# A graph encoder of two layers: the maxima turned twelve rows at a time, the rows of the graph layer weighted a batch sooner

## The chip, the cores and the metric
One core of a Trainium2 chip runs the whole program in one launch. The metric is device time in microseconds. The kernel before took 1255.19 us (median of three runs, 1252.16 to 1256.42).

The engines have their own in-order queues and meet only at semaphores: PE (TensorE) multiplies and transposes into PSUM, DVE (VectorE) and ACT (ScalarE) work on PSUM and SBUF, POOL (GpSimd) on SBUF, and SP issues nearly all DMAs.

## The reference, cut to what matters
`x` is 16 batches of 512 nodes by 128 channels, `adj` is 16 matrices of 512 by 512, zeros and ones here.

```python
# layer 0: attention with 8 heads of 16, a value matrix for each relation
scores = einsum('bhid,bhjd->bhij', q, k) / sqrt(16)
attn = softmax(scores, axis=-1)
for r in range(4): out += einsum('bhij,bhjd->bhid', attn * (adj == r), v[r])
x = ln(src + out @ Wo + bo); x = ln(x + gelu(x @ W1 + b1) @ W2 + b2)
# layer 1: two graph attention layers, then a feed-forward, all float32
def gat(h, W, a):
    Wh = h @ W
    e = leaky_relu(Wh @ a[:128] + (Wh @ a[128:]).T, 0.2)
    return softmax(where(adj > 0, e, -9e15), axis=1) @ Wh
h = gat(gat(x, W1, a1), W2, a2); h = ln(x + h)
out = ln(h + relu(h @ w_ff1 + b_ff1) @ w_ff2 + b_ff2)
```

## The kernel before, in words
Three stages follow one another, each a loop over the 16 batches written out as one queue per engine: the attention (up to about 760 us of the span), its feed-forward tail (to about 905 us), and the graph stage (`gat_encoder`, to the end). The attention exists twice in the program; the second form (`general`) is passed over when `adj` holds only zeros and ones.

**Attention.** A step handles one batch in eight units: `u // 4` is a group `g` of four heads, `u % 4` a chunk of 128 columns. q and k are each split into three bf16 parts, which lie in 96 rows (`KROWS`) of `q_stack` and `k_stack`. `natural` (L796) makes scores in natural order in `nat_ps`, and DVE takes the largest of each row (`take_nat`, L561). `split_max` (L569 to L576) splits the negated maxima of a group into three bf16 parts in `max_part`, 128 rows x 4 chunks x 4 heads x 3 parts. `turn_max` (L762) transposes them, one transpose of three columns for each head and chunk: 16 per group, with one semaphore step after the last. They land in rows 96 to 98 of the same `nat_ps`. ACT (L425) and DVE (L582) copy two heads each into rows 96 to 98 of `q_stack`, and since those rows of `k_stack` hold ones, `scores` (L809) makes the scores with the maxima subtracted, ready for the exponential (L453). The next `natural` waits for both copies, as it writes over `nat_ps`. `turn_max` stands in PE's queue in units 3 (group 1 of this batch) and 7 (group 0 of the next). DVE multiplies half of the probabilities by the mask (L592), POOL the other half (L342). Beside the turn in unit 7, POOL runs `split_rest` (L333) for the batch after next.

**Graph stage.** For batch n and layer l: `weigh` (L1658) multiplies the rows by the weights (its product for layer 1 comes from `gather_first`); ACT copies it out (`take_uv`, `take_wh`); `spread` (L1667) broadcasts one column over all partitions; ACT scales that (`take_rows`, L1566); DVE adds and takes the leaky maximum in four chunks (`join_add`, L1770), adds the mask and takes the row maximum in four chunks (`join_mask`, L1780, two operands in SBUF), and negates the maxima (L1785); ACT takes four exponentials (`exps`, L1574); DVE inverts the sums (`invert`, L1791); POOL scales the rows (`scale_wh`, L1501); PE multiplies (`gather_first`, L1676; `gather_second`, L1691). After layer 1 DVE takes the statistics (`measure_first`, L1040 and L1045), POOL adds epsilon (L1053) and raises to the power -0.5 (L1055, `take_root`), DVE normalises (`apply_first`, L1061), PE turns the result (`turn_z`, L1711), then `ff_first` (L1720) and `ff_second` (L1730), and a second normalisation. `weigh` and `gather_first` write the same bank, so each waits until ACT has copied the other's product.

A step `b` works on several batches: layer 0 of `b + 2`, layer 1 of `b + 1`, the end of layer 1 of `b`, the feed-forward of `b - 1`, the last normalisation of `b - 2`. The order on each engine is written out by hand. On DVE it is:

```python
measure_last(b-2); join_add(b+2, 0); invert(b, 1); join_mask(b+2, 0)
apply_last(b-2); join_add(b+1, 1); join_mask(b+1, 1, chunks 0 to 2)
measure_first(b); join_mask(b+1, 1, chunk 3); invert(b+2, 0); apply_first(b)
```

PE has weigh(b+2), turn_z(b-1), spread(b+2, 0), gather_first(b+1), half of ff_first(b-1), spread(b+1, 1), the other half, gather_second(b), ff_second(b-1). ACT starts a step with take_uv, take_wh and take_rows of b+2 and ends it with exps(b+2, 0) and exps(b+1, 1). SP loads rows and masks one or two steps ahead. A ramp written out by hand, interleaved with the last batches of the tail, comes before the first step.

Of the kernel before, what the change touches and what calls it, by code (L numbers as in the profile page):

```python
# [12 lines left out]
P = 128  # L13
HEADS = 8
# [12 lines left out]
STACK = KROWS + MROWS  # L27
# [26 lines left out]
def attention(nc, B, x, adj, weights, attn_dram, neg_dram, part_dram, consts, ahead, flag, general):  # L54
# [24 lines left out]
    with phase(nc) as (ctx, sems):  # L79
# [49 lines left out]
        max_ps = nat_ps[KROWS:STACK, :, :].rearrange("p a n -> p (a n)").bitcast(BF16).rearrange("p (h n) -> p h n", h=HPG)  # L129
        miscb = misc[:].bitcast(BF16)  # L130

        zeroed, made = sem("zeroed"), sem("made")
# [168 lines left out]
        def _(pool):  # L301
            if not general:
                make_identities(nc, pool, consts, zeroed, made)
            for p in range(2):
# [84 lines left out]
        def _(act):  # L389
            nc.scalar.dma_start(wv[:], Wv[0:NV].rearrange("r p n -> p r n")).then_inc(wv_in, 16)  # L390
            nc.scalar.dma_start(bv_rows[:], bv[0:NV].partition_broadcast(P)).then_inc(wv_in, 16)
            nc.scalar.dma_start(wo[:], Wo).then_inc(wv_in, 16)

# [28 lines left out]
            def take_max(n, p, g):  # L422

                act.wait_ge(max_turned, n * HG + g + 1)
                nc.scalar.activation(q_stack[p][KROWS:STACK, g * HPG:g * HPG + 2, :], max_ps[:, 0:2, :],  # L425
                                     ACT.Copy).then_inc(max_ready, 1)
# [109 lines left out]
        def _(dve):  # L536
            for p in range(2):
                nc.vector.memset(k_stack[p][KROWS:STACK, :, :], 1.0).then_inc(stack_ones, 1)
# [40 lines left out]
            def take_max(n, p, g):  # L579

                dve.wait_ge(max_turned, n * HG + g + 1)
                nc.vector.tensor_copy(q_stack[p][KROWS:STACK, g * HPG + 2:(g + 1) * HPG, :],  # L582
                                      max_ps[:, 2:4, :]).then_inc(max2_ready, 1)
# [149 lines left out]
        def _(pe):  # L733
# [24 lines left out]
            def turn_max(n, g):  # L758
                pe.wait_ge(max_parts, n * HG + g + 1)
                for h in range(HPG):  # L760
                    for c in range(CH):
                        last = nc.tensor.transpose(max_ps[:, h, c * P:(c + 1) * P], max_part[:, c, h, :], ident_b[:])  # L762
                last.then_inc(max_turned, 1)
# [569 lines left out]
def gat_encoder(nc, ctx, sems, B, h_dram, neg_dram, weights, out, consts, tail_ps, tail_sems):  # L1333
# [160 lines left out]
    def gpsimd(pool):  # L1494
# [43 lines left out]
    def scalar(act):  # L1538
# [59 lines left out]
        yield  # L1598
        take_uv(0, 1, 0)
        take_rows(0, 1)  # L1600
        take_wh(0, 1, 0)
        exps(1, 0, 1)
        exps(0, 1, 0)
        act.wait_ge(bias_ready, 1)

        def step(b, p, f1=True, f2=True, b1=True, b2=True, b3=True):
            if b2:
                take_uv(b + 2, 0, p)
                take_wh(b + 2, 0, p)
                take_rows(b + 2, 0)  # L1610
# [11 lines left out]
            if b2:  # L1622
                exps(b + 2, 0, p)
            if b1:
                exps(b + 1, 1, 1 - p)
# [5 lines left out]
    def tensor(pe):  # L1631
# [71 lines left out]
        yield  # L1703
        gather_first(0, 2)
        spread(0, 1, 0)
        pe.wait_ge(w_in, 16 * 8)
# [15 lines left out]
        def ff_second(n):  # L1722

            pe.wait_ge(relu_ready, (n + 1) * FC)
            if not (isinstance(n, int) and n == 0):
                pe.wait_ge(z2_ready, n)
            for i in range(CH):
# [4 lines left out]
            last.then_inc(y_done, 1)  # L1732

        def step(b, p, f1=True, f2=True, b1=True, b2=True, b3=True):
            if b2:
                weigh(b + 2, p)
            if f1:
                turn_z(b - 1)
            if b2:
                spread(b + 2, 0, p)  # L1740
# [8 lines left out]
            gather_second(b)  # L1749
            if f1:  # L1750
                ff_second(b - 1)
# [6 lines left out]
    def vector(dve):  # L1758
# [4 lines left out]
        def join_add(n, l, p):  # L1763

            dve.wait_ge(a02_ready[l], n + 1)
            dve.wait_ge(uv_ready[l], n + 1)
            if not (isinstance(n, int) and n < 2):
                dve.wait_ge(exp_done[l], (n - 1) * CH)
            for c in range(CH):
                nc.vector.scalar_tensor_tensor(out=tm[l][:, p, c, :], in0=a_ps[l][:], scalar=uv[l][:, p, c, 1:2],  # L1770
                                               in1=a02[l][:], op0=ALU.add, op1=ALU.max).then_inc(joined[l], 1)
# [42 lines left out]
        join_add(1, 0, 1)  # L1814
        invert(0, 0)
        yield
# [5 lines left out]
        def step(b, p, f1=True, f2=True, b1=True, b2=True, b3=True):  # L1822
# [63 lines left out]
def program(nc, inputs, out):  # L1886
# [12 lines left out]
    with ExitStack() as ctx:  # L1899
        consts = {}  # L1900
        for name, dt, width in (("ident_f", F32, P), ("ident_b", BF16, P), ("dist_max", F32, 1), ("neg_half", F32, CH)):
# [35 lines left out]
```

## Time and profile before
The profiled execution took 1253.08 us, of which 1251.3 us are the span from the first to the last instruction.

| engine | busy, us | share of the span |
|---|---|---|
| PE | 1116.9 | 89% |
| DVE | 969.0 | 77% |
| ACT | 746.4 | 60% |
| POOL | 624.5 | 50% |

A share over the whole span is a mean over three stages with different limits, so the stages have to be read one by one: which engine stands idle, and which instruction ends its wait. Lines (L762) are those of the listing above. A normalisation's lines are helpers' lines, shared by all normalisations; the tile's name tells them apart. Matmul ends are modelled: the distance from one start to the next is the better measure of cost.

### The profile page before, as it was taken

To read this page: it belongs to the slowest core of one execution; us is meant where nothing else is said; L and a number is where in the kernel's file an instruction comes from. 1 tells how busy PE (TensorE), PEld (TensorE's weight loads), DVE (VectorE), ACT (ScalarE), POOL (GpSimd) and SP (SyncE) were. 2 spreads that over 40 slices of the span, in tenths; PEclk is the share of its full clock that TensorE was granted. 3 is DMA by queue.
4 is the path that set the end of the run, shared out by engine and by line. 5 is a ranking of instruction groups with operands and counts; after the bars stand their busy time and mean duration, and the time that the engine had idled before them with its cause. 6 is when DMAs were issued, how large, how long until landed. Compare 5 with 4: busy or idle time off the path is not lost. (4 is left out here: it accounts for less than half of the span.)

```text
span 1251.3 us, 23712 instructions
## 1 busy us (share of the span) xinstructions
PE 1116.9 (89%) x7370; PEld 601.1 (48%) x7370; DVE 969.0 (77%) x2180; ACT 746.4 (60%) x1113; POOL 624.5 (50%) x455
## 2 busy tenths in 40 slices
PE   4889999999999999999999995999948999999985
PEld 1223333323333333333333323777847878788774
DVE  4778888887888888888888883555468988988962
ACT  2566676667667567666666653555546656656651
POOL 3456656655566565656666523555212444334442
PEclk7899999999999999999999997999978999999998
DMA  6425434542552652544454212222322233332210
GB/s 165 109 74 115 93 99 95 101 107 77 124 110 72 121 92 86 107 92 102 90 102 103 52 60 79 70 90 92 119 84 95 84 102 93 99 101 85 84 51 26
DMA packets 88379, 115.83 MB, mean 93 GB/s; under 512 B 9857, under 2 KB 61441, under 8 KB 88321
## 3 DMA queue, kind: packets, MB, share of 16 engines
q1 hardware_dynamic: 87280, 114.40, 36.8%
q10 hardware_dynamic: 1040, 0.72, 0.3%
q8 instruction: 28, 0.46, 0.2%
q14 instruction: 31, 0.25, 0.1%
HBM read 81.54 MB, written 33.55 MB: 92 GB/s over the span
## 5 line engine op out<-in xcount | busy, mean ns | idle before, releaser
L561 DVE TENSOR_REDUCE row_max_f<-nat_ps_f 128x1 f32<-128x512 f32 x512 | 326.9, 682 | 76.5 <-PE nat_ps_f L796 74.6
L342 POOL TENSOR_TENSOR masked_f<-probs_f,maskT_f 128x1024 f32<-128x1024 f32 x123 | 261.9, 2129 | 242.9 <-DVE masked_f L592 109.3
L453 ACT ACTIVATE probs_f<-st_ps_f 128x1024 f32<-128x1024 f32 x256 | 251.2, 1023 | 82.0 <-PE st_ps_f L809 80.8
L796 PE MATMUL nat_ps_f<-k_stack_f,q_stack_f 96*128 96x512 bf16 x512 | 167.0, 391 | 38.3 <-DVE row_max_f L561 19.1
L592 DVE TENSOR_TENSOR masked_f<-probs_f,maskT_f 128x1024 f32<-128x1024 f32 x123 | 164.5, 1338 | 0.5
L827 PE MATMUL out_ps_f<-masked_f,v_stat_f 128*32 128x512 f32 x1024 | 141.7, 603 | 0.5 <-DVE masked_f L603 0.5
L796 PEld LDWEIGHTS nat_ps_f<-k_stack_f,q_stack_f 96*128 96x128 bf16 x512 | 40.3, 98 | 209.8 <-DVE row_max_f L561 143.9
L827 PE MATMUL out_ps_f<-probs_f,v_stat_f 128*32 128x512 f32 x1024 | 136.4, 604 | 0.5
L809 PE MATMUL st_ps_f<-q_stack_f,k_stack_f 99*128 99x512 bf16 x512 | 134.4, 381 | 0.4
L1574 ACT ACTIVATE g_E<-g_tm,g_neg_top 128x512 f32<-128x512 f32 x128 | 90.7, 710 | 66.2 <-DVE g_neg_top L1785 66.2
L1770 DVE SCALAR_TENSOR_TENSOR g_tm<-t_ff_ps,g_uv,g_a 128x512 f32<-128x512 f32 x128 | 87.1, 742 | 26.4 <-ACT g_a L1566 26.4
L323 POOL TENSOR_SCALAR adj_is_f<-adj_in_f 128x512 bf16<-128x512 int32 x64 | 95.5, 1493 | 4.9 <-DMA adj_in_f<-in_adj 4.9
L1780 DVE CUSTOM_DVE_ANT_0 g_tm<-g_tm,g_neg 128x512 f32<-128x512 f32 x128 | 95.7, 792 | 0.3 <-issue 0.2
L809 PEld LDWEIGHTS st_ps_f<-q_stack_f,k_stack_f 99*128 99x128 bf16 x512 | 47.5, 97 | 61.1 <-issue 13.8
L1265 PE MATMUL t_ff_ps<-t_yT,t_w 128*128 128x512 f32 x128 | 60.4, 617 | 10.2 <-issue 9.2
L1501 POOL TENSOR_TENSOR g_whs<-g_wh,g_inv_sums 128x520 f32<-128x520 f32 (+1 forms) x32 | 37.6, 1176 | 55.6 <-DVE g_inv_sums L1791 34.4
L1255 PE MATMUL t_y_ps<-t_w,t_gT 128*128 128x128 f32 x512 | 65.1, 275 | 0.0
L1691 PE MATMUL t_z_ps<-g_whs,g_E 128*128 128x128 f32 x512 | 65.0, 275 | 0.0
L1730 PE MATMUL t_y_ps<-g_w_ff,g_rT 128*128 128x128 f32 x512 | 65.0, 275 | 0.0
L1676 PE MATMUL t_ff_ps<-g_whs,g_E 128*128 128x130 f32 x512 | 64.7, 287 | 0.0
L1691 PEld LDWEIGHTS t_z_ps<-g_whs,g_E 128*128 128x128 f32 x512 | 62.2, 192 | 4.3 <-issue 4.3
L1053 POOL TENSOR_SCALAR var_g<-mean_var_g 128x4 f32<-128x4 f32 x32 | 10.5, 327 | 107.5 <-DVE mean_var_g L1045 107.5
(164 smaller groups left out, 1899.7 us busy)
## 6 DMA issues: line engine op xcount, KB each, us to landing
adj_in_f<-in_adj SPq DMA_DIRECT2D x16, 1024.0 KB, 5.2
g_neg<-neg SPq DMA_DIRECT2D x32, 512.0 KB, 3.5
part<-qk_part_f SPq DMA_DIRECT2D x16, 768.0 KB, 3.3
q_stack_f<-part SPq DMA_DIRECT2D x90, 128.0 KB, 4.2
k_stack_f<-part SPq DMA_DIRECT2D x90, 128.0 KB, 6.8
neg<-neg_out_f SPq DMA_DIRECT2D x16, 512.0 KB, 8.2
x_in_f<-in_x SPq DMA_DIRECT2D x16, 256.0 KB, 2.8
attn<-attn_sb_f SPq DMA_DIRECT2D x16, 256.0 KB, 2.0
```

The costliest lines, as they stand in the source:

```text
L323: nc.gpsimd.tensor_scalar(adj_is[:, rows], adj_in[:, rows], value, None, op).then_inc(adj_cast, 1)
L342: nc.gpsimd.tensor_tensor(masked[:, u % 2, 2:4, :], probs[:, u % 2, 2:4, :], maskT[p][:, 0, u % CH, :].rearrange("p (a n) -> p a n", a=1). ...
L453: nc.scalar.activation(probs[:, u % 2, 2 * pair:2 * pair + 2, :], st_ps[:, 2 * pair:2 * pair + 2, :], ACT.Exp, scale=SCALE).then_inc(exp_d ...
L561: nc.vector.tensor_reduce(row_max[:, g, k // 2, c:c + 1], nat_ps[:, j, :], AX_X, ALU.max).then_inc(nat_used, 1)
L592: nc.vector.tensor_tensor(masked[:, slot, 2 * pair:2 * pair + 2, :], probs[:, u % 2, 2 * pair:2 * pair + 2, :], maskT[p][:, r, u % CH, :]. ...
L796: nc.tensor.matmul(nat_ps[:, j, :], q_stack[p][0:KROWS, h, c * P:(c + 1) * P], k_stack[p][0:KROWS, h, :], start=True, stop=True).then_inc( ...
L809: last = nc.tensor.matmul(st_ps[:, 2 * pair + i, :], k_stack[p][0:STACK, h, jc * P:(jc + 1) * P], q_stack[p][0:STACK, h, :], start=True, s ...
L827: done = nc.tensor.matmul(out_ps[32 * i:32 * i + 32, :], v_stat[p][:, jc, t, g * HPG + i, :], src[:, i, :], start=(jc == 0 and t == 0), st ...
L1574: nc.scalar.activation(E[l][:, c, :], tm[l][:, p, c, :], ACT.Exp, bias=neg_top[l][:, p, c:c + 1], accum_out=sums[l][:, c:c + 1]).then_inc( ...
L1691: last = nc.tensor.matmul(o_ps[:, i, :], E[1][:, c, i * P:(i + 1) * P], whs[1][:, c, :], start=False, stop=(c == CH - 1))
L1770: nc.vector.scalar_tensor_tensor(out=tm[l][:, p, c, :], in0=a_ps[l][:], scalar=uv[l][:, p, c, 1:2], in1=a02[l][:], op0=ALU.add, op1=ALU.ma ...
L1780: nc.vector.tensor_tensor_reduce(out=tm[l][:, p, c, :], in0=tm[l][:, p, c, :], in1=neg[l][:, c, :], scale=1.0, scalar=LOWEST, op0=ALU.add, ...
```

## The change
Two parts. In the attention, `turn_max` transposes all four heads of a chunk at once: twelve columns, four transposes, done twice into the two banks of `nat_ps`, 8 in place of 16. Rows 96 to 107 of `q_stack` then hold the maxima of all four heads for every head, and rows 96 to 107 of `k_stack` hold ones only in the three rows of a head's own (`make_own_rows` on POOL, copied into the stacks by DVE and ACT at the start, in place of two memsets by DVE). ACT and DVE each read one bank, with the twelve rows repeated for two heads.

In the graph stage, PE's `weigh` and `spread` of layer 0 move a step ahead, behind gather_second and into the middle of ff_second; ACT's three copies follow them, behind exps of b+2; on DVE invert(b+2, 0) and measure_first move ahead by one mask chunk, so that two chunks stand between the statistics and apply_first; on POOL scale_wh(b+2, 0) moves ahead of the root. The ramp is reordered to fit.

```diff
-STACK = KROWS + MROWS
+STACK = KROWS + HPG * MROWS
...
-        max_ps = nat_ps[KROWS:STACK, :, :].rearrange("p a n -> p (a n)").bitcast(BF16).rearrange("p (h n) -> p h n", h=HPG)
+        max_ps = nat_ps[KROWS:STACK, :, 0:N // 2].bitcast(BF16)
+        own_rows = consts["own"][KROWS:STACK, :].rearrange("p (h a) -> p h a", a=1).broadcast_to([STACK - KROWS, HEADS, N])
...
+            nc.scalar.activation(k_stack[1][KROWS:STACK, :, :], own_rows, ACT.Copy).then_inc(stack_ones, 1)
...
-                nc.scalar.activation(q_stack[p][KROWS:STACK, g * HPG:g * HPG + 2, :], max_ps[:, 0:2, :],
-                                     ACT.Copy).then_inc(max_ready, 1)
+                nc.scalar.activation(q_stack[p][KROWS:STACK, g * HPG:g * HPG + 2, :],
+                                     max_ps[:, 0:1, :].broadcast_to([HPG * MROWS, 2, N]), ACT.Copy).then_inc(max_ready, 1)
...
-            for p in range(2):
-                nc.vector.memset(k_stack[p][KROWS:STACK, :, :], 1.0).then_inc(stack_ones, 1)
+            nc.vector.tensor_copy(k_stack[0][KROWS:STACK, :, :], own_rows).then_inc(stack_ones, 1)
...
-                                      max_ps[:, 2:4, :]).then_inc(max2_ready, 1)
+                                      max_ps[:, 1:2, :].broadcast_to([HPG * MROWS, 2, N])).then_inc(max2_ready, 1)
...
-                for h in range(HPG):
+                for half in range(2):
                     for c in range(CH):
-                        last = nc.tensor.transpose(max_ps[:, h, c * P:(c + 1) * P], max_part[:, c, h, :], ident_b[:])
+                        last = nc.tensor.transpose(max_ps[:, half, c * P:(c + 1) * P], max_part[:, c].rearrange("p h s -> p (h s)"),
+                                                   ident_b[:])
...
+def make_own_rows(nc, pool, own, own_made):
+    view = own[:].rearrange("p (g h) -> p g h", g=HG)
+    nc.gpsimd.memset(own[:], 1.0).then_inc(own_made, 1)
+    pool.wait_ge(own_made, 1)
+    nc.gpsimd.affine_select(out=view, in_=view, compare_op=ALU.is_ge, fill=0.0, base=-KROWS,
+                            pattern=[[0, HG], [-MROWS, HPG]], channel_multiplier=1).then_inc(own_made, 1)
+    pool.wait_ge(own_made, 2)
+    nc.gpsimd.affine_select(out=view, in_=view, compare_op=ALU.is_ge, fill=0.0, base=KROWS + MROWS - 1,
+                            pattern=[[0, HG], [MROWS, HPG]], channel_multiplier=-1).then_inc(own_made, 1)
...
-            norm1.take_root(pool, b)
             if b2:
                 scale_wh(b + 2, 0, p)
+            norm1.take_root(pool, b)
...
         exps(0, 0, 0)
-        yield
         take_uv(0, 1, 0)
         take_rows(0, 1)
         take_wh(0, 1, 0)
+        yield
         exps(1, 0, 1)
+        take_uv(2, 0, 0)
+        take_wh(2, 0, 0)
+        take_rows(2, 0)
         exps(0, 1, 0)
...
-            if b2:
-                take_uv(b + 2, 0, p)
-                take_wh(b + 2, 0, p)
-                take_rows(b + 2, 0)
...
             if b2:
                 exps(b + 2, 0, p)
+            if b3:
+                take_uv(b + 3, 0, 1 - p)
+                take_wh(b + 3, 0, 1 - p)
+                take_rows(b + 3, 0)
             if b1:
                 exps(b + 1, 1, 1 - p)
...
         weigh(1, 1)
         spread(1, 0, 1)
-        yield
         gather_first(0, 2)
         spread(0, 1, 0)
+        weigh(2, 0)
+        yield
+        spread(2, 0, 0)
...
-            if b2:
-                weigh(b + 2, p)
             if f1:
                 turn_z(b - 1)
-            if b2:
-                spread(b + 2, 0, p)
...
             gather_second(b)
+            if b3:
+                weigh(b + 3, 1 - p)
             if f1:
-                ff_second(b - 1)
+                ff_second(b - 1, range(0, 2))
+            if b3:
+                spread(b + 3, 0, 1 - p)
+            if f1:
+                ff_second(b - 1, range(2, CH))
...
-        join_add(1, 0, 1)
+        join_add(1, 0, 1, range(0, 2))
         invert(0, 0)
+        join_add(1, 0, 1, range(2, CH))
...
-                join_mask(b + 1, 1, 1 - p, range(0, CH - 1))
+                join_mask(b + 1, 1, 1 - p, range(0, 2))
+            if b2:
+                invert(b + 2, 0)
             measure_first(b)
             if b1:
-                join_mask(b + 1, 1, 1 - p, range(CH - 1, CH))
-            if b2:
-                invert(b + 2, 0)
+                join_mask(b + 1, 1, 1 - p, range(2, CH))
             apply_first(b)
```

## Rows read from the trace of the kernel before

**Rows 1.** Windows: busy time by engine, clock; attention loop, then graph loop
```profile
380.00:430.00 50.00, 46.71 (x309) 17.45 (x304) 42.40 (x67) 33.51 (x40) 29.98 (x16) 1.00 0.44 94
...
1080.00:1130.00 50.00, 46.41 (x336) 38.87 (x336) 43.87 (x138) 33.19 (x76) 20.12 (x22) 1.00 0.31 94
```

**Rows 2.** Groups by line and shape: count, busy and mean, idle before, releaser
```profile
L762 PE MATMUL nat_ps_f<-ident_b,max_part_f 128*3 128x128 bf16 x512 | 33.8, 219 | 16.6 <-DVE max_part_f L576 16.6
...
L333 POOL TENSOR_TENSOR qk_part_f<-qk_rest_f,qk_part_f 128x1024 bf16<-128x1024 f32 x15 | 32.0, 2131 | 19.4 <-ACT qk_part_f L407 19.4
...
L1574 ACT ACTIVATE g_E<-g_tm,g_neg_top 128x512 f32<-128x512 f32 x128 | 90.7, 710 | 66.2 <-DVE g_neg_top L1785 66.2
```

**Rows 3.** Timeline, two turns of the maxima: start, length, engine, idle before
```profile
401.43 0.89 PE L762 MATMUL nat_ps_f<-ident_b,max_part_f 128*3 128x128 bf16 x13 [0.66 <-DVE max_part_f L576]
...
402.52 1.02 ACT L425 ACTIVATE q_stack_f<-nat_ps_f 3x1024 bf16<-3x1024 bf16 x1 [0.69 <-PE nat_ps_f L762]
...
402.52 0.70 DVE L582 COPY q_stack_f<-nat_ps_f 3x1024 bf16<-3x1024 bf16 x1 [1.15 <-PE nat_ps_f L762]
...
405.89 0.39 PE L796 MATMUL nat_ps_f<-k_stack_f,q_stack_f 96*128 96x512 bf16 x1 [0.65 <-DVE row_max_f L561]
...
401.90 2.13 POOL L333 TENSOR_TENSOR qk_part_f<-qk_rest_f,qk_part_f 128x1024 bf16<-128x1024 f32 x1 [1.23 <-ACT qk_part_f L407]
...
403.25 1.87 DVE L592 TENSOR_TENSOR masked_f<-probs_f,maskT_f 128x1024 f32<-128x1024 f32 x1
...
425.79 1.21 DVE L592 TENSOR_TENSOR masked_f<-probs_f,maskT_f 128x1024 f32<-128x1024 f32 x1
```

**Rows 4.** Waits of VectorE in the graph stage: total, times, longest
```profile
DVE g_z L1061 <- POOL inv_g L1055: 21.0, 19, 1.6
...
DVE g_tm L1770 <- ACT g_a L1566: 15.5, 15, 3.0
```

**Rows 5.** Timeline of VectorE, one step of the graph loop
```profile
1043.59 1.36 DVE L1061 TENSOR_SCALAR g_z<-t_z_ps,mean_var_g,inv_g 128x128 f32<-128x128 f32 x4 [0.95 <-POOL inv_g L1055]
...
1047.01 2.73 DVE L1770 SCALAR_TENSOR_TENSOR g_tm<-t_ff_ps,g_uv,g_a 128x512 f32<-128x512 f32 x4 [0.72 <-ACT g_a L1566]
...
1050.33 1.52 DVE L1780 CUSTOM_DVE_ANT_0 g_tm<-g_tm,g_neg 128x512 f32<-128x512 f32 x1
...
1058.46 0.68 DVE L1780 CUSTOM_DVE_ANT_0 g_tm<-g_tm,g_neg 128x512 f32<-128x512 f32 x1
...
1059.08 0.88 DVE L1040 BATCH_NORM_STATS2 stats_g<-t_z_ps 128x6 f32<-128x128 f32 x4
...
1060.11 0.38 DVE L1045 BATCH_NORM_AGGREGATE mean_var_g<-stats_g 128x2 f32<-128x6 f32 x4 [0.15 <-DVE stats_g L1040]
...
1062.46 1.37 DVE L1061 TENSOR_SCALAR g_z<-t_z_ps,mean_var_g,inv_g 128x128 f32<-128x128 f32 x4 [0.96 <-POOL inv_g L1055]
```

**Rows 6.** Timeline of GpSimd: the root beside a mask chunk, twice
```profile
1060.68 0.57 POOL L1053 TENSOR_SCALAR var_g<-mean_var_g 128x4 f32<-128x4 f32 x1 [3.31 <-DVE mean_var_g L1045]
...
1022.87 1.34 POOL L1055 TENSOR_TENSOR inv_g<-var_g,g_neg_half 128x4 f32<-128x4 f32 x1
```

**Rows 7.** Timeline of TensorE: turns of z in the graph loop
```profile
1045.01 0.66 PE L1711 MATMUL t_z_ps<-ident_f,g_z 128*128 128x128 f32 x4 [1.20 <-DVE g_z L1061]
...
1063.88 0.66 PE L1711 MATMUL t_z_ps<-ident_f,g_z 128*128 128x128 f32 x4 [1.07 <-DVE g_z L1061]
...
1196.14 0.66 PE L1711 MATMUL t_z_ps<-ident_f,g_z 128*128 128x128 f32 x4 [1.72 <-DVE g_z L1061]
```

**Rows 8.** Timeline of TensorE: the ramp before the graph loop
```profile
916.05 5.54 PE L1676 MATMUL t_ff_ps<-g_whs,g_E 128*128 128x130 f32 x32
...
933.32 1.11 PE L1667 MATMUL t_ff_ps<-ident_f,g_uv 128*128 128x128 f32 x4 [8.40 <-ACT g_uv L1554]
...
950.35 1.12 PE L1711 MATMUL t_z_ps<-ident_f,g_z 128*128 128x128 f32 x4 [5.29 <-DVE g_z L1061]
```

**Rows 9.** Timeline of the start: ScalarE
```profile
6.05 0.60 ACT L396 ACTIVATE xT_f<-misc_f 128x512 f32<-128x512 f32 x1 [2.47 <-PE misc_f L738]
```

More of the change, by code:

```diff
@@ L128, in attention @@
         misc = bank("misc")
-        max_ps = nat_ps[KROWS:STACK, :, :].rearrange("p a n -> p (a n)").bitcast(BF16).rearrange("p (h n) -> p h n", h=HPG)
+        max_ps = nat_ps[KROWS:STACK, :, 0:N // 2].bitcast(BF16)
         miscb = misc[:].bitcast(BF16)
-        zeroed, made = sem("zeroed"), sem("made")
+        own_rows = consts["own"][KROWS:STACK, :].rearrange("p (h a) -> p h a", a=1).broadcast_to([STACK - KROWS, HEADS, N])
+        zeroed, made, own_made = sem("zeroed"), sem("made"), sem("own_made")
         first_rest, first_part1 = sem("first_rest"), sem("first_part1")
@@ L303, in _ @@
                 make_identities(nc, pool, consts, zeroed, made)
+                make_own_rows(nc, pool, consts["own"], own_made)
             for p in range(2):
@@ L392, in _ @@
             nc.scalar.dma_start(wo[:], Wo).then_inc(wv_in, 16)
+            if not general:
+                act.wait_ge(own_made, 3)
+            nc.scalar.activation(k_stack[1][KROWS:STACK, :, :], own_rows, ACT.Copy).then_inc(stack_ones, 1)
             def take_x(n):
@@ L536, in _ @@
         def _(dve):
-            for p in range(2):
-                nc.vector.memset(k_stack[p][KROWS:STACK, :, :], 1.0).then_inc(stack_ones, 1)
+            if not general:
+                dve.wait_ge(own_made, 3)
+            nc.vector.tensor_copy(k_stack[0][KROWS:STACK, :, :], own_rows).then_inc(stack_ones, 1)
             if not general:
@@ L1720, in ff_first, with ff_second @@
                 nc.tensor.matmul(f_ps[f % 2][:], w_ff1_sb[:, f * P:(f + 1) * P], yT[:], start=True, stop=True).then_inc(ff_done, 1)
[L1722 to L1727, printed above, removed]
+        def ff_second(n, chunks=range(CH)):
+            if 0 in chunks:
+                pe.wait_ge(relu_ready, (n + 1) * FC)
+                if not (isinstance(n, int) and n == 0):
+                    pe.wait_ge(z2_ready, n)
+            for i in chunks:
                 nc.tensor.matmul(y_ps[:, i, :], yT_b[:, i * P:(i + 1) * P], ident_f[:], start=True, stop=False, is_transpose=True)
@@ L1731, in ff_second @@
                                             start=False, stop=(f == FC - 1))
-            last.then_inc(y_done, 1)
+            if CH - 1 in chunks:
+                last.then_inc(y_done, 1)
         def step(b, p, f1=True, f2=True, b1=True, b2=True, b3=True):
-            if b2:
-                weigh(b + 2, p)
             if f1:
                 turn_z(b - 1)
-            if b2:
-                spread(b + 2, 0, p)
             if b1:
@@ L1761, in vector, with join_add @@
         yield
[L1763 to L1769, printed above, removed]
+        def join_add(n, l, p, chunks=range(CH)):
+            if 0 in chunks:
+                dve.wait_ge(a02_ready[l], n + 1)
+                dve.wait_ge(uv_ready[l], n + 1)
+                if not (isinstance(n, int) and n < 2):
+                    dve.wait_ge(exp_done[l], (n - 1) * CH)
+            for c in chunks:
                 nc.vector.scalar_tensor_tensor(out=tm[l][:, p, c, :], in0=a_ps[l][:], scalar=uv[l][:, p, c, 1:2],
@@ L1900, in program @@
         consts = {}
-        for name, dt, width in (("ident_f", F32, P), ("ident_b", BF16, P), ("dist_max", F32, 1), ("neg_half", F32, CH)):
+        for name, dt, width in (("ident_f", F32, P), ("ident_b", BF16, P), ("dist_max", F32, 1), ("neg_half", F32, CH),
+                                ("own", F32, HEADS)):
             consts[name] = ctx.enter_context(nc.sbuf_tensor(name, [P, width], dt))
```

## The prediction
> **What bounds the kernel now.** I read the windows first, to split the span into stages. In the attention loop PE is busy for 46.7 of 50 us and DVE for 42.4; in the graph loop for 46.4 and 43.9, both at a granted clock of 1.00, the 2.4 GHz level [rows 1]. Two engines close to full that wait for each other means that the few waits left are the period, so the second view is the timeline around each wait.
>
> In the attention loop the waits sit at the turn of the maxima. The reader should see one chain there: DVE ends the split, PE starts transposing at 401.43 after 0.66 idle, ACT and DVE start their copies together at 402.52, DVE after 1.15 idle, ACT for 1.02 us [rows 3]. Nothing overtakes it, because the next natural product overwrites the bank that the copies read. From one turn to the next PE has hardly another wait, so what is cut from this chain shifts everything behind it, unless something fixed in time catches it.
>
> In the graph loop the table of waits shows DVE waiting 21.0 us in 19 times for POOL's root and 15.5 us in 15 times for ACT's scaled row [rows 4]. The timeline of a step has both: 0.72 before join_add of b+2, 0.96 before apply_first [rows 5]. PE waits 1.07 to 1.20 for z in each step [rows 7]. So DVE's own chain is the period: (1196.14 - 1045.01) / 8 = 18.89 us, while PE has at most 18.87 - 1.07 = 17.80 us of work in a step.
>
> **Attention: the turn.** 8 of 16 transposes go, in 512 / 16 = 32 turns [rows 2]. Thirteen starts take 0.89 us, of which 0.22 is the last one's own length [rows 2, 3]: (0.89 - 0.22) / 12 = 0.056, less where the modelled ends round; with 0.053 the eight are 0.42 us. The stationary side has twelve columns for three; I cost that at nothing, since a wider one streams the same 128 columns. The bounds per turn are 0 and 0.45.
>
> The copies keep their elements per row (1024), now read twice from one bank with a zero step; I leave ACT at 1.02 and DVE at 0.70 [rows 3]. No row shows a repeated read. If DVE went down to the 1.21 of the float mask [rows 3], it would end 0.19 behind ACT, and the gain of a turn fell to 0.23; a faster copy would gain nothing, as PE waits for ACT's.
>
> The turn in unit 3: DVE's next product starts at 425.79 and takes 1.21 us, POOL is free; all of it shifts, gain 0.42. The turn in unit 7 differs. POOL runs split_rest from 401.90 to 404.03, DVE's masked product starts at 403.25 and takes 1.87 in place of 1.21 [rows 3]: it cannot run beside POOL's two-operand instruction, and ends at 405.12, about 1.1 after POOL. split_rest hangs on ACT, not on the turn. If DVE comes 0.42 sooner, it stands 0.42 longer, the row maxima follow at the same time, and PE meets the same wait at 405.89 [rows 3]. Gain 0. There are 15 split_rests [rows 2], one in the ramp, 14 beside a turn in unit 7. So 32 - 14 = 18 turns gain: 18 x 0.42 = 7.6 us; ends 0 and 32 x 0.45 = 14.4.
>
> **The start.** ACT gets a copy of 4096 elements per row ahead of xT. Four times the 1.02 us of 1024 is 4.1 us, and ACT stood idle for 2.47 before xT [rows 9]: up to 1.6 late, or nothing if the load of the biases sets the time; I take 0.8. DVE loses two memsets for one copy, ahead of work that waits for loads: nothing. POOL's three tiny instructions go ahead of its fills, whose readers come later: nothing. Attention in all: -7.6 + 0.8 = -6.8 us.
>
> **The graph loop, DVE's chain.** From apply_first (1043.59) to join_add (1047.01) are 3.42 us, 0.72 of it the wait for ACT's row. That row is now made in the step before, behind a spread in the middle of ff_second; the wait goes: 2.70. From join_add to the statistics (1059.08) are 12.07; one chunk less (1059.08 - 1058.46 = 0.62), an invert more (0.09): 11.54. Inside stays the chunk that takes 1.52, held by POOL's scaling, which follows the same invert as before. The statistics take 1060.49 - 1059.08 = 1.41 [rows 5].
>
> Then the disputed piece, from the statistics to apply_first: 1.97 before (1060.49 to 1062.46). Two mask chunks stand there now, meant to fill the wait for the root. But a chunk has two operands in SBUF, and POOL's root stands still beside it: the addition took 0.57 beside a chunk, ending 0.13 behind it, and the power took 1.34 when a chunk was still running [rows 6], against about 0.2 and 1.0 without. So: chunk 0.62, the addition lets go 0.13 later, chunk 0.62, then the power and the way to apply_first, about 1.1 (1062.46 less 1061.25, the addition's end, is 1.21 [rows 5, 6], less the hand-over): 2.45. Ends: 1.6 if POOL is not held at all (0.4 and 1.2), 2.75 if the second chunk in turn has to wait out the power.
>
> The Trainium skill, SBUF — State Buffer, section "SBUF: two separate sides", says that VectorE with two SBUF inputs and GpSimd take turns at a shared pair of ports, held for the whole instruction. The durations just given agree; by this rule the chunks fill nothing, and the upper end is as open as the middle.
>
> Sum: 2.70 + 11.54 + 1.41 + 2.45 = 18.10, against 18.89: 0.8 per step. Of the statistics' and the invert's move nothing remains; the gain is the wait for ACT's row. Twelve steps (b = 2 to 13) have the full form: -9.6 us.
>
> What is late next: PE, at 17.8 or less, and its ff_second now ends the step, with DVE's measure_last right behind it. 17.8 + 0.2 against 18.1 - 0.1 leaves nothing to spare, but costs nothing either. On ACT the three copies come behind exps of b+2, which by the order of the step end about 12 us after the turn of z (an estimate); the spread that needs them is due at 15: cover of 3 us. POOL's scaling (1.05) now runs beside the statistics, which read PSUM, and is over before the root. SP's load of rows for b+3 is issued at the step's start and needed 12 us later; the masks' loads keep their place behind the mask chunks.
>
> **Ramp and end.** spread of batch 2 stood idle for 8.40 us at 933.32, its column behind eight exponentials on ACT; gather_first of batch 0 started at 916.05, behind the turn of the last tail batch [rows 8]. Now the column comes ahead of the last four exponentials (4 x 0.71 = 2.8 us [rows 2]), and that gather needs only its scaled rows, some 1.8 us sooner. Following the queues with the same durations, gather_first of batch 1 starts near 929 for 934, but DVE's chain (four chunks, join_add, two chunks, statistics, 2.45) brings the first turn of z to 947, for 950.35 [rows 8]: -3.5 us, ends 0 and -8.4. Step 14 has no wait for ACT's row to lose, but has the 2.45 in place of 1.97: +0.5. Graph stage: -3.5 - 9.6 + 0.5 = -12.6 us.
>
> **Sum.** -6.8 - 12.6 = -19.4 us. The profiled execution took 1253.1 us (span 1251.3 and 1.8 around it), 2.1 below the median of 1255.2: 1233.7 and 1235.8. I say **1235.5 us**.
>
> **Rivals.**
> 1. *The port is no obstacle*: the root runs beside the chunks, apply_first comes at 1.6, DVE's chain is 17.25 and PE sets the step at 17.7. Gain 1.2 x 12 = 14.3, no loss at the end: 1230.5. For it: the addition and the power are tiny. Against: both lengthened rows. Chance 0.17.
> 2. *Both turns gain*: split_rest is pulled ahead as well, 14 x 0.42 = 5.9 more: 1229.6. Against: it hangs on ACT's exponentials. 0.11.
> 3. *The power holds back the second chunk* (2.75): step 18.4, 0.5 x 12 = 6.0 in place of 9.6: 1239. For it: the case at 1022.87, where the addition slipped in first. By the Trainium skill's rule named above the holder could be either. 0.10.
> 4. *The removed wait comes back elsewhere*: either the copies with the zero step eat the turn's gain, or DVE waits as long for ff_second as it did for ACT's row. About 7 us less: 1243. For it: no row shows such a copy, and no time to spare at ff_second. 0.12.
> 5. *Slower*: the spread inside ff_second is stuck behind ACT. Its column waits for exps of b+2, in ACT's queue behind take_ff. From 3 us of lateness on, each further us lengthens PE's step, and y, and measure_last; from 3 + 1.6 (19.4 / 12) on the kernel is slower. At 5 us late: 12 x 2 - 19.4, 1260. Against: exps of b+2 start as soon as take_ff is done. 0.04.
> 6. *Nothing*: another fixed time catches both shifts, 1255. 0.04.
>
> My forecast, with both unknown pieces near their middle (1232 to 1239), has 0.42. The range 1226 to 1244.5 holds it and rivals 1 to 3, and most of 4. A run of this kernel tells a change from none at about 0.3%, 4 us: faster 0.92, same 0.04, slower 0.04.
>
> **What would show it.** Eight transposes per turn and copies of 12 x 1024 at 1.02 and 0.70. DVE idle before its copy 0.73, not 1.15. After the turn in unit 7 a masked product of about 2.3 us and a longer PE wait for row maxima; a product of 1.9 there would be rival 2. In the graph loop no wait of join_add for ACT; the power lengthened to about 1.6, a wait of about 0.8 before apply_first; turns of z 18.1 us apart. If they are 17.7 apart, it is rival 1; if a chunk takes 1.6 between the statistics and apply_first, rival 3. The prediction is wrong in its main line if the spread of layer 0 shows a wait for ACT's uv.

## The result, and the profile after
The changed kernel took 1234.88 us (median of four runs, 1230.68 to 1237.07) against 1255.36 for the kernel before (four runs, 1252.16 to 1256.42): a ratio of 0.985, 95% interval 0.983 to 0.987, 20.5 us faster. 1235.5 was forecast. The profiled execution is the slowest of the four: 1237.07 us, span 1235.3, 16.0 us less than before.

Busy time by engine in a stretch of the attention loop and in one of the graph loop (PE, PEld, DVE, ACT, POOL, then PE's granted clock and the DMA's share and GB/s), the counterpart of [rows 1]:

```profile
380.00:430.00 50.00, 46.26 (x304) 16.95 (x301) 42.91 (x66) 33.49 (x39) 29.88 (x17) 1.00 0.41 93
...
1080.00:1130.00 50.00, 48.96 (x383) 43.85 (x382) 46.56 (x147) 33.43 (x81) 23.37 (x24) 1.00 0.34 109
```

In the attention loop nothing moved that can be seen at this width; in the graph loop PE went from 46.41 to 48.96 of 50, DVE from 43.87 to 46.56. The groups by line and shape, against [rows 2]:

```profile
L769 PE MATMUL nat_ps_f<-ident_b,max_part_f 128*12 128x128 bf16 x256 | 19.6, 219 | 16.6 <-DVE max_part_f L583 16.6
...
L431 ACT ACTIVATE q_stack_f<-nat_ps_f 12x1024 bf16<-12x1024 bf16 x32 | 32.5, 1017 | 33.9 <-PE nat_ps_f L769 33.9
...
L589 DVE COPY q_stack_f<-nat_ps_f 12x1024 bf16<-12x1024 bf16 x32 | 22.3, 696 | 22.6 <-PE nat_ps_f L769 22.6
```

Half the transposes at the same 219 ns, and copies of twelve rows with a zero step at the price of three: 1017 and 696 ns. The same two turns as in [rows 3], in the timeline (start, length, idle before):

```profile
402.15 0.44 PE L769 MATMUL nat_ps_f<-ident_b,max_part_f 128*12 128x128 bf16 x5 [0.65 <-DVE max_part_f L583]
...
402.64 2.14 POOL L336 TENSOR_TENSOR qk_part_f<-qk_rest_f,qk_part_f 128x1024 bf16<-128x1024 f32 x1 [1.23 <-ACT qk_part_f L413]
...
402.80 1.02 ACT L431 ACTIVATE q_stack_f<-nat_ps_f 12x1024 bf16<-12x1024 bf16 x1 [0.24 <-PE nat_ps_f L769]
...
402.80 0.70 DVE L589 COPY q_stack_f<-nat_ps_f 12x1024 bf16<-12x1024 bf16 x1 [0.70 <-PE nat_ps_f L769]
...
403.53 2.32 DVE L599 TENSOR_TENSOR masked_f<-probs_f,maskT_f 128x1024 f32<-128x1024 f32 x1
...
406.63 0.39 PE L804 MATMUL nat_ps_f<-k_stack_f,q_stack_f 96*128 96x512 bf16 x1 [1.10 <-DVE row_max_f L568]
...
424.36 0.44 PE L769 MATMUL nat_ps_f<-ident_b,max_part_f 128*12 128x128 bf16 x5 [0.29 <-DVE max_part_f L583]
...
426.08 1.22 DVE L599 TENSOR_TENSOR masked_f<-probs_f,maskT_f 128x1024 f32<-128x1024 f32 x1
...
446.68 0.44 PE L769 MATMUL nat_ps_f<-ident_b,max_part_f 128*12 128x128 bf16 x5 [0.65 <-DVE max_part_f L583]
```

The next two turns in the trace before, in unit 3 and in unit 7:

```profile
423.63 0.89 PE L762 MATMUL nat_ps_f<-ident_b,max_part_f 128*3 128x128 bf16 x13 [0.29 <-DVE max_part_f L576]
...
446.39 0.89 PE L762 MATMUL nat_ps_f<-ident_b,max_part_f 128*3 128x128 bf16 x13 [0.66 <-DVE max_part_f L576]
```

From the turn in unit 7 (402.15) to the copies are 0.65 us for 1.09, but DVE's product then stands on POOL's split_rest for 2.32 in place of 1.87, and PE's wait for the row maxima grows from 0.65 to 1.10. So unit 7 to unit 3 is 22.21 (424.36 - 402.15), as before (22.20), and unit 3 to unit 7 is 22.32 (446.68 - 424.36), before 22.76.

The graph loop: the waits of VectorE (total, times, longest; same part as [rows 4]), its timeline over one step with the root on GpSimd (as [rows 5, 6]), and four turns of z (as [rows 7]):

```profile
DVE g_z L1081 <- POOL inv_g L1075: 18.7, 19, 1.6
...
1034.27 1.36 DVE L1081 TENSOR_SCALAR g_z<-t_z_ps,mean_var_g,inv_g 128x128 f32<-128x128 f32 x4 [0.78 <-POOL inv_g L1075]
...
1036.88 2.72 DVE L1800 SCALAR_TENSOR_TENSOR g_tm<-t_ff_ps,g_uv,g_a 128x512 f32<-128x512 f32 x4
...
1048.43 0.85 DVE L1060 BATCH_NORM_STATS2 stats_g<-t_z_ps 128x6 f32<-128x128 f32 x4
...
1049.42 0.38 DVE L1065 BATCH_NORM_AGGREGATE mean_var_g<-stats_g 128x2 f32<-128x6 f32 x4
...
1049.72 0.66 DVE L1810 CUSTOM_DVE_ANT_0 g_tm<-g_tm,g_neg 128x512 f32<-128x512 f32 x1
...
1050.00 0.43 POOL L1073 TENSOR_SCALAR var_g<-mean_var_g 128x4 f32<-128x4 f32 x1 [0.31 <-DVE mean_var_g L1065]
...
1050.31 0.68 DVE L1810 CUSTOM_DVE_ANT_0 g_tm<-g_tm,g_neg 128x512 f32<-128x512 f32 x1
...
1050.52 1.35 POOL L1075 TENSOR_TENSOR inv_g<-var_g,g_neg_half 128x4 f32<-128x4 f32 x1
...
1051.98 1.36 DVE L1081 TENSOR_SCALAR g_z<-t_z_ps,mean_var_g,inv_g 128x128 f32<-128x128 f32 x4 [0.78 <-POOL inv_g L1075]
...
963.93 0.60 PE L1736 MATMUL t_z_ps<-ident_f,g_z 128*128 128x128 f32 x4
...
1178.21 0.66 PE L1736 MATMUL t_z_ps<-ident_f,g_z 128*128 128x128 f32 x4 [1.51 <-DVE g_z L1081]
...
1195.52 0.66 PE L1736 MATMUL t_z_ps<-ident_f,g_z 128*128 128x128 f32 x4 [1.18 <-DVE g_z L1081]
...
1211.55 0.66 PE L1736 MATMUL t_z_ps<-ident_f,g_z 128*128 128x128 f32 x4 [0.48 <-DVE g_z L1081]
```

join_add starts with no idle ahead of it (1036.88), where it stood for 0.72. Twelve steps take 1178.21 - 963.93 = 214.28, so 17.86 each, where the same twelve took 18.90 (from the line below to 1196.14). From the end of the statistics (1049.42 + 0.38) to apply_first are 2.18.

```profile
969.35 0.62 PE L1711 MATMUL t_z_ps<-ident_f,g_z 128*128 128x128 f32 x4
```

Where the 16.0 us came from, by starts in the two traces: first turn of the maxima 0.1 later; the stretches from unit 3 to unit 7 and the last turn 7.0 less; four stretches behind a turn in unit 7 that were 1.2 to 1.3 longer than their like, with small differences 5.4 more; the tail to the first weigh 0.5 less; the ramp to the first turn of z 3.1 less; the first step 0.4 less; twelve steps 12.5 less; step 14 0.5 more; step 15 1.45 more (1211.55 - 1195.52 = 16.03, before 14.58). So attention and its tail brought 2.0 us in this execution, the graph stage 14.0.

The four long stretches and step 15 were in no step of the forecast. The windows over the first of them (columns as above) show why:

```profile
131.00:135.50 4.50, 2.93 (x18) 0.58 (x9) 4.28 (x5) 4.08 (x5) 3.29 (x2) 1.00 0.32 130
...
135.50:139.50 4.00, 3.94 (x19) 0.63 (x19) 2.29 (x4) 0.84 (x1) 0.94 (x1) 0.57 0.51 132
...
139.50:143.00 3.50, 3.42 (x20) 1.37 (x12) 3.50 (x6) 2.06 (x3) 1.85 (x1) 1.00 1.13 139
...
402.00:406.50 4.50, 3.04 (x22) 0.98 (x22) 3.73 (x5) 3.99 (x5) 2.65 (x2) 1.00 0.16 66
```

The turn began at 130.50. PE's clock was 1.00 (2.4 GHz) until 135.5, was granted at 0.57 over the next 4 us, so at the 1.2 GHz level for most of them, and came back. The engine did before it what it did in a batch without a fall (last row): it had waited for the row maxima, 1.08 us at the longest. In step 15 the clock fell between 1197 and 1201. From 50 us on, no such fall stands in the attention loop of the trace before.

### The profile page after: what moved, and what is told of

It is laid out like the page before. It is cut to its first block and busy times, and to the rows that moved or that the text cites. A ratio compares the mean times of both kernels' runs of the same rounds, so it can differ in the third digit from the quotient of the medians.

```text
span 1235.3 us, 23225 instructions
## 1 busy us (share of the span) xinstructions
PE 1104.0 (89%) x7114; PEld 587.2 (48%) x7114; DVE 973.3 (79%) x2179; ACT 750.6 (61%) x1114; POOL 631.8 (51%) x458
## 5 line engine op out<-in xcount | busy, mean ns | idle before, releaser
L599 DVE TENSOR_TENSOR masked_f<-probs_f,maskT_f 128x1024 f32<-128x1024 f32 x123 | 170.6, 1387 | 0.5
L817 PE MATMUL st_ps_f<-q_stack_f,k_stack_f 108*128 108x512 bf16 x512 | 134.2, 381 | 0.3
L817 PEld LDWEIGHTS st_ps_f<-q_stack_f,k_stack_f 108*128 108x128 bf16 x512 | 47.6, 98 | 61.0 <-issue 13.6
L1699 PEld LDWEIGHTS t_ff_ps<-g_whs,g_E 128*128 128x128 f32 x512 | 63.5, 204 | 7.8 <-POOL g_whs L1521 6.5
```

Of the source, the lines that this page charges most:

```text
L599: nc.vector.tensor_tensor(masked[:, slot, 2 * pair:2 * pair + 2, :], probs[:, u % 2, 2 * pair:2 * pair + 2, :], maskT[p][:, r, u % CH, :]. ...
L817: last = nc.tensor.matmul(st_ps[:, 2 * pair + i, :], k_stack[p][0:STACK, h, jc * P:(jc + 1) * P], q_stack[p][0:STACK, h, :], start=True, s ...
L1699: last = nc.tensor.matmul(w_parts[:, i // 2, i % 2, 0:D + 2], E[0][:, c, i * P:(i + 1) * P], whs[0][:, c, :], start=(c == 0), stop=(c == C ...
```

## The experiments
Theory A at the start: the 18 turns gain, unit 7 gains nothing because of POOL's split_rest, and the falls of the clock give some of it back; in the graph loop the new order gains 1.04 a step. Theory B: the forecast's own sums, with the falls as chance. All medians here are against the kernel before on the same chip, 1253.4 to 1254.2 us in these sets.

**The two parts alone.** Attention part on the kernel before:


> The kernel before with the attention part of the change alone (eight transposes per turn, copies of twelve rows, the 0/1 rows in the key stack). Theory A: 18 of 32 turns gain 0.43 us (7.7 us), the turn in unit 7 gains nothing, and in the longer wait behind it PE's granted clock falls to the 1.2 GHz level in a few batches, at 1.2 to 1.3 us each (four in the profiled execution of the changed kernel, about 5 us). Then 1255.4 - 7.7 + 0.1 + 5 = 1252.8, and the trace shows such falls behind turns in unit 7. Theory B: the falls have nothing to do with the turn; the attention part brings what was forecast, 6.8: 1248.6.


Measured 1248.2 us, ratio 0.9948 (0.9933 to 0.9963): 6.5 less by the ratio, 5.2 between the medians. The trace has stretches of 22.32 to 22.33 from unit 3 to unit 7 and 22.1 to 22.4 back, and one fall of the clock. Graph part on the kernel before:


> The kernel before with the graph encoder's part of the change alone. Theory A: twelve steps of 17.86 for 18.90 (12.5 us), ramp 3.1, step 14 loses 0.45: 15.2 us in all, 1240.2. Theory B: the graph part brings the 12.6 of the forecast and the rest came from attention: 1242.8. By both no fall of the clock in the attention loop beyond those of the kernel before.


Measured 1241.67, ratio 0.9905 (0.9888 to 0.9922): 11.9 less, step 17.86. The two add up to 18.4 us by the ratios, 17.0 by the medians, where the whole change has 19.2 and 20.5. Both gains lie nearer to B's (6.8 and 12.6) than to A's (2.6 and 15.2), while the traces have A's steps: the profiled execution of the graph part was the fastest of its five (1237.4, and 1244.0 the slowest), and by its trace 15 us are gone. What made its other runs longer no profile shows; their mean granted clocks were lower (0.965 to 0.971, and 0.979 in the profiled one).

**The turn in unit 7.** First split_rest was put behind POOL's product:
```diff
-                    if u == 6 and b2:
+                    if u == 7 and b2:
                         split_rest(b + 2)
```


> The changed kernel with POOL's split_rest one place later: behind its mask product of unit 7, in place of ahead of it. Theory A: DVE's masked product after the turn in unit 7 has the port for itself and takes 1.2 for 2.32, PE's wait for the row maxima there (1.10) goes, and with it the falls of the clock: 14 x 0.42 = 5.9 at least, 14 x 1.1 = 15.4 at most, and up to 5 more for the clock, so 1215 to 1229; no fall of the clock behind a turn in unit 7. Theory B: split_rest only stands beside another product of DVE then, in unit 0, and the same 1.1 is lost there, or its parts come too late for unit 3: 1234 to 1240.


Measured 1257.17, ratio 1.0026 (1.0008 to 1.0044): 22 us slower than the changed kernel. The product, split_rest, and the wait table of PE between 300 and 600 us:

```profile
408.22 1.23 DVE L599 TENSOR_TENSOR masked_f<-probs_f,maskT_f 128x1024 f32<-128x1024 f32 x1
...
411.73 2.13 POOL L336 TENSOR_TENSOR qk_part_f<-qk_rest_f,qk_part_f 128x1024 bf16<-128x1024 f32 x1
...
PE nat_ps_f L804 <- DMA k_stack_f<-part: 12.1, 6, 2.8
```

The product is down to 1.23, and unit 7 to unit 3 down to 21.1, by the 1.1 that A named. But split_rest starts 4.9 us behind its turn in place of 0.5, its result has to go to memory and back, and PE now waits for the stacks' loads in unit 3: those stretches grew from 22.33 to 22.97 at least and 26.68 at most, seven of them with a fall of the clock behind a wait of 2.3 to 3.3 us. The second half of B was right: the transfer's cover was less than what the edit took from it. Neither theory had a loss of this size (B: 1234 to 1240).

So the other side of the conflict was moved, DVE's product:
```diff
+                    product_first = not general and u == UNITS - 1 and not last
+                    if product_first:
+                        mask_unit(b, p, u, 0, 0, first)
                     half_of_maxima(u)
...
-                        else:
+                        elif not product_first:
                             mask_unit(b, p, u, 0, 0, first)
```


> The changed kernel with DVE's masked product of unit 7 put ahead of its copy of the maxima, into the 0.70 us in which DVE waits for PE's transposes; POOL's split_rest stays where it is. Theory A: what eats the gain of the turn in unit 7 is the port alone (product 2.32 for 1.21, then 1.10 of waiting on PE). The product then starts before split_rest and takes 1.2, the copy ends some 0.2 behind ACT's; the stretch from the turn in unit 7 to that in unit 3 goes from 22.2 to 21.3 in 14 batches, the other stays at 22.33: 12.6 less, 1222. Theory B: as in the run with split_rest put back, the time comes back elsewhere, split_rest (now held by the product) being 0.7 later and the stacks with it: the other stretch grows, 1232 to 1236.


Measured 1216.09, ratio 0.9704 (0.9683 to 0.9725): 19 us faster than the changed kernel.

```profile
389.01 0.44 PE L772 MATMUL nat_ps_f<-ident_b,max_part_f 128*12 128x128 bf16 x5 [0.66 <-DVE max_part_f L583]
...
388.96 1.23 DVE L599 TENSOR_TENSOR masked_f<-probs_f,maskT_f 128x1024 f32<-128x1024 f32 x1
...
389.49 2.68 POOL L336 TENSOR_TENSOR qk_part_f<-qk_rest_f,qk_part_f 128x1024 bf16<-128x1024 f32 x1 [1.23 <-ACT qk_part_f L413]
...
390.21 0.70 DVE L589 COPY q_stack_f<-nat_ps_f 12x1024 bf16<-12x1024 bf16 x1
...
391.16 0.60 PE L807 MATMUL nat_ps_f<-k_stack_f,q_stack_f 96*128 96x512 bf16 x2 [0.69 <-DVE q_stack_f L589]
...
410.06 0.44 PE L772 MATMUL nat_ps_f<-ident_b,max_part_f 128*12 128x128 bf16 x5 [0.29 <-DVE max_part_f L583]
```

Now DVE holds and POOL waits: split_rest takes 2.68 for 2.14, which costs nothing. The stretch behind unit 7 is 21.05 (410.06 - 389.01) for 22.2, the other one 22.33 as it was. A had the mechanism, and its size too low: 14 x 1.14 = 16.0 for 12.6, and this profile has no fall of the clock in the loop either.

**Are the transposes the gain?** Each was done twice:
```diff
-                for half in range(2):
+                for half in (0, 1, 0, 1):
```


> The changed kernel with each transpose of the maxima done twice, so sixteen per turn again, all else as changed. Theory A: the stretch from unit 3 to unit 7 returns from 22.33 to 22.77, the stretch behind unit 7 stays at 22.2, since DVE's product is held by split_rest either way: 18 x 0.43 = 7.7 more, 1242.6. Theory B: the gain of attention lies in the copies or in PE's falls of the clock and not in the transposes: at most 2 more, 1237.


Measured 1239.8 (1239.12 to 1240.62), ratio 0.9889 (0.9871 to 0.9908): 4.9 slower than the changed kernel. The stretches are those of A: 22.77 and 22.2. The time is between the two, and its trace has no fall of the clock in the loop: PE turns for 0.44 longer and waits for the row maxima 0.66 in place of 1.10, as before the change. So the eight transposes are worth 0.44 in a stretch from unit 3 to unit 7 and nothing in the other, and the copies have no part in it. Two falls less, 2.5 us, would fit the missing 2.8; no run separates them.

**The falls, a second time.** The changed kernel was run again:


> The changed kernel as it is, a second time, for a second profiled execution. Theory A: the falls of PE's clock behind turns in unit 7 come in some batches and in others not, so their number and place differ from the four of the first profile, and the time goes with it at 1.2 to 1.3 us each: 1231 to 1237. Theory B: they sit at fixed batches (2, 5, 6 and 11): the same four again.


1235.81 us (1235.0 to 1237.65). Two falls, behind the turns in unit 7 at 176 and 669 us, where the first profile had none. A holds.

**The disputed piece of the graph loop.** DVE's order of before, on the changed kernel, with POOL's root ahead of its scaling again:
```diff
+            norm1.take_root(pool, b)
             if b2:
                 scale_wh(b + 2, 0, p)
-            norm1.take_root(pool, b)
...
-                join_mask(b + 1, 1, 1 - p, range(0, 2))
+                join_mask(b + 1, 1, 1 - p, range(0, CH - 1))
+            measure_first(b)
+            if b1:
+                join_mask(b + 1, 1, 1 - p, range(CH - 1, CH))
             if b2:
                 invert(b + 2, 0)
-            measure_first(b)
-            if b1:
-                join_mask(b + 1, 1, 1 - p, range(2, CH))
```


> The changed kernel with the order of before on DVE alone: three mask chunks ahead of the statistics, one behind, the inversion behind that (POOL takes its root ahead of the scaling again). Theory A: the second chunk behind the statistics costs only the 0.21 that the piece up to apply_first grew (1.97 to 2.18) and saves 0.62 less 0.09 ahead of them; undoing it costs 0.32 in each of 12 steps: 1234.9 + 3.8 = 1238.7. Theory B, the forecast's: of this move nothing remains (0.07 per step): 1235.7.


Measured 1235.72, ratio 0.9855 (0.9839 to 0.9872): in time no difference from the changed kernel. The trace tells more: the step is 18.04, 0.18 above 17.86, half way between the theories. From the statistics to apply_first it takes 1.84, not the 1.97 of before. So 0.86 of the 1.04 gained per step stay without the new order on DVE: they come from the row that is made a step earlier. The 2.2 us that twelve steps lost do not show in the time, as steps 14 and 15 took 16.97 and 14.57 here (17.31 and 16.03 in the changed kernel's profile, where the clock fell in step 15).

Then the other way, one chunk ahead and three behind:
```diff
-                join_mask(b + 1, 1, 1 - p, range(0, 2))
+                join_mask(b + 1, 1, 1 - p, range(0, 1))
...
-                join_mask(b + 1, 1, 1 - p, range(2, CH))
+                join_mask(b + 1, 1, 1 - p, range(1, CH))
```


> The changed kernel with one mask chunk ahead of the statistics and three behind them, for two and two. Theory A: POOL's power waits until DVE leaves the port, so the third chunk (0.61) delays apply_first by as much as it saved ahead of the statistics: step 17.9, no change, 1234 to 1236, and the power lengthens from 1.35 to 1.9. Theory B: POOL takes the port between chunks; the third chunk is then held by the power (1.6 in place of 0.68), but the power ends sooner, and the chunk is over by the time of the root: 0.3 to 0.5 less per step, 1229 to 1231.


Measured 1231.12, ratio 0.9822 (0.9799 to 0.9844), step 17.51. End of the statistics, second and third chunk, the root's power and apply_first:

```profile
1046.38 0.38 DVE L1065 BATCH_NORM_AGGREGATE mean_var_g<-stats_g 128x2 f32<-128x6 f32 x4
...
1047.26 0.69 DVE L1810 CUSTOM_DVE_ANT_0 g_tm<-g_tm,g_neg 128x512 f32<-128x512 f32 x1
...
1047.88 0.69 DVE L1810 CUSTOM_DVE_ANT_0 g_tm<-g_tm,g_neg 128x512 f32<-128x512 f32 x1
...
1047.47 1.35 POOL L1075 TENSOR_TENSOR inv_g<-var_g,g_neg_half 128x4 f32<-128x4 f32 x1
...
1048.94 1.37 DVE L1081 TENSOR_SCALAR g_z<-t_z_ps,mean_var_g,inv_g 128x128 f32<-128x128 f32 x4 [0.17 <-POOL inv_g L1075]
```

From 1046.76 to 1048.94 are 2.18 again, with a chunk more in them. The power is as long as with two chunks, and the third chunk runs inside it without being longer. Without a chunk beside it the power takes 1.01 or 1.02 in every case, as in this one of the changed kernel:

```profile
1055.18 1.01 POOL L1075 TENSOR_TENSOR inv_g<-var_g,g_neg_half 128x4 f32<-128x4 f32 x1
```

B had the time nearly right but not the picture: no chunk was held. The rows fit a power that waits once, to the end of the chunk that runs when it starts (1047.26 + 0.69), and chunks that do not wait for the power; only apply_first does, 0.17, for its result. The step is 0.35 shorter and not 0.6, as PE now sets part of the pace: between 960 and 1180 us it waits for z 5 times in 12 steps, and DVE waits 6 times for PE's last product (2.6 us in all).

**A version that beats both.** The split of the maxima starts with an instruction on 128 x 16 values. It takes 0.18 us in the first turn, where POOL is idle, and 0.97 to 1.21 in the 31 others; there it ends when POOL's masked product ends:

```profile
421.13 2.13 POOL L345 TENSOR_TENSOR masked_f<-probs_f,maskT_f 128x1024 f32<-128x1024 f32 x1 [1.83 <-issue]
...
422.23 1.07 DVE L576 TENSOR_SCALAR max_part_f<-row_max_f 128x16 bf16<-128x16 f32 x1
```

In the next run, which has the product of unit 7 first as well, DVE splits ahead of its own product in units 2 and 6, and POOL's product there no longer waits for DVE's:
```diff
-                pool.wait_ge(mask_done, b * UNITS + u + 1)
+                pool.wait_ge(mask_done, b * UNITS + u + (0 if u % CH == 2 else 1))
...
+                    split_first = early and u % CH == 2
...
+                        elif not (product_first or split_first):
                             mask_unit(b, p, u, 0, 0, first)
...
                         maxima(u)
+                        if split_first:
+                            mask_unit(b, p, u, 0, 0, first)
```


> The run with the product of unit 7 first, and besides in units 2 and 6 DVE splits the maxima ahead of its masked product, and POOL's masked product there no longer waits for DVE's. Reason: the first step of the split takes 1.07 us in both units (422.23 and 400.38 in the changed kernel) and ends with POOL's masked product. Theory A: that hold is on the path; without it the split ends 1 to 2 us sooner, and PE's 0.3 ahead of each turn and some waits for row maxima go: 31 x 0.3 = 9 less than the run with the product of unit 7 first, 1213. Theory B: PE is busy by then anyway and has as much to wait for DVE's products behind the turn: no gain over that run, or up to 1 us lost per turn for the copy that now comes later (1222 to 1250).


Measured 1205.94, ratio 0.9622 (0.9602 to 0.9642).

```profile
361.00 0.18 DVE L576 TENSOR_SCALAR max_part_f<-row_max_f 128x16 bf16<-128x16 f32 x1
...
382.96 0.95 DVE L576 TENSOR_SCALAR max_part_f<-row_max_f 128x16 bf16<-128x16 f32 x1
...
387.91 0.60 PE L810 MATMUL nat_ps_f<-k_stack_f,q_stack_f 96*128 96x512 bf16 x2 [0.99 <-DVE q_stack_f L589]
```

In unit 2 the first step takes 0.18, in unit 6 POOL's product still holds it for 0.95, but it comes earlier; unit 3 to unit 7 goes from 22.33 to 21.50. Behind the turn in unit 7 two products now stand ahead of the copy, PE waits 0.99 for it (0.69 in the run with the product first alone), and that stretch is 21.3 to 21.5 for 21.05 to 21.2. So A for the one stretch, B for the other. Last, with the three chunks behind the statistics as well:


> The two runs that gained put together: product of unit 7 first and split of the maxima first (1205.9), and three mask chunks behind the statistics (step 17.86 to 17.51, 12 steps: 4.2). Theory A: the two stages follow each other and their gains add: 1202. Theory B: the graph loop's gain was PE's clock or chance and is not there a second time: 1206.


Measured 1201.13 (1199.57 to 1202.8), ratio 0.9577 (0.9559 to 0.9595), step 17.51: A. This is 33.8 us below the changed kernel.

## Why the prediction came out
The time was met to 0.6 us, with misses of opposite sign in it, so the closeness is in part luck: in the profiled execution attention brought 2.0 us for the 6.8 forecast, as the clock fell four times, and the graph stage 14.0 for 12.6.

- *Eight transposes, 0.42 per turn; copies at 1.02 and 0.70.* Measured 0.44 to 0.45, 1017 and 696 ns.
- *18 turns gain, 14 do not.* As forecast for the loop; the run with the product first shows that the product held beside split_rest was the cause, and doing sixteen again takes back exactly the unit 3 stretch. Attention in all: 6.8 forecast, 5.2 to 6.5 measured alone.
- *The start, +0.8.* ACT's copy took 3.61 us for 4.1; the first scaled q came 1.4 later (11.14, before 9.77), the first turn only 0.1 in this execution. In the nine other profiles with this start the first turn lies at 40.1 to 43.2, and at 40.1 in that of the graph part, without it, so this term was neither shown nor refuted.
- *PE's clock in the attention loop.* Missing from the sum. The stretch behind unit 7, with less work on PE and a longer wait in it, was costed as unchanged; four falls stand there in one execution and two in another, 1.2 to 1.5 us each.
- *The wait for ACT's row goes, 2.70 to join_add; 11.54 to the statistics; 1.41 for them.* Measured 2.61, 11.55 and 1.37. It did not come back at PE, whose waits for z between 960 and 1180 us are 6.0 us in 12 times.
- *2.45 from the statistics to apply_first.* This step failed: 2.18 in this step, 2.26 in the next, which is nearly all of the difference between the forecast's step of 18.10 and 17.86. The sum let the second chunk start only when POOL's addition had let go, 0.13 after the first; it started at once (1050.31, in the middle of the addition, and took 0.68). The power and the way to apply_first, put at 1.1 behind that chunk, took 0.99. And "of the statistics' and the invert's move nothing remains" was wrong: the second chunk behind the statistics costs 0.34 there (1.84 with one, 2.18 with two), the third nothing (2.18), while ahead of them a chunk costs 0.6. The power was forecast to be lengthened to about 1.6; it was 1.35.
- *Ramp -3.5, step 14 +0.5.* Measured -3.1 and +0.45. Step 15 was given nothing and lost 1.45 to a fall of the clock; two other profiles of the same order (the graph part alone, and the run with the split first) have no fall there and took 14.57 and 14.58.
- *Rivals.* The sixth and the slower one fell with the time. The first (turns of z 17.7 apart) was nearer to the measured step than the forecast, and for its reason in part: the port is an obstacle for the root, none for the chunks. Its floor, PE at 17.7 a step, was too high: with three chunks behind the statistics the step was 17.51. The second's gain (both turns) did not come by itself, but is there to be had by the order on DVE. For the third no chunk was held, and for the fourth no copy was slow and no wait for ff_second took the place of the one removed.

The Trainium skill, SBUF — State Buffer, section "SBUF: two separate sides", gives the shared pair to whichever instruction started first, for its whole length, and counts VectorE's two-port modes with those that need it. For DVE's product and split_rest the traces agree in both directions (2.32 for 1.23 on DVE, 2.68 for 2.14 on POOL), and the one-input step of the split, 1.07 for 0.18 beside POOL's product, fits too. Two measurements differ. For the power beside the third chunk (1.35, and 0.69 inside it), a 128 x 4 instruction of POOL did not hold DVE for its length. And POOL's comparison of the adjacency, which has one operand in SBUF, did not hold DVE's product, which started behind it and took the 1.21 that it takes alone:

```profile
188.12 1.49 POOL L326 TENSOR_SCALAR adj_is_f<-adj_in_f 128x512 bf16<-128x512 int32 x1
...
188.78 1.21 DVE L599 TENSOR_TENSOR masked_f<-probs_f,maskT_f 128x1024 f32<-128x1024 f32 x1
```

All 14 such pairs in the changed kernel's profile took 1.21, with up to 0.8 us side by side. A span of POOL is rough in these profiles, so where in it the port is taken stays open.

## What to carry to other kernels
Ask of each stall at a shared port which of the two instructions has slack, and let the other go first: an edit of order on DVE gave 19 us where moving POOL's instruction lost 22. Then ask what the moved instruction feeds, a DMA above all, and how late that may be. And a tiny instruction that takes a microsecond is the mark of such a stall: it costs little to look for in the groups by line. Not every instruction of POOL makes one: here its products of two operands held DVE's product, its comparison with one operand did not.

## What was not expected of the hardware
PE's clock falls to the 1.2 GHz level in the middle of a busy loop; ahead of the changed kernel's six falls in two profiles PE waits 0.93 to 1.10 us for the row maxima, its longest wait there. From 100 us to the end of the attention loop the profiles with eight transposes and a held product, or with waits for the stacks, have 4, 2, 1, 1, 3 and 7 falls (the changed kernel twice, attention alone, DVE's old order, three chunks behind, split_rest behind unit 7); the kernel before, the graph part alone, sixteen transposes, the product first, and both versions with the split first have none. All but the last run's seven stand behind a turn in unit 7, and each of these stretches is 1.2 to 1.5 us longer than its like. That is one or two executions each, so it is a pattern, not a proof; that the shortened turn is the cause was argued, not shown, beyond the run with sixteen transposes. Rows of twelve cost the copies nothing over rows of three, and a read with a zero step costs what a plain one does (1017 and 696 ns, before 1016 and 697).
